# Block diagonal keys of the rope steps by four ScalarE copies, residual sums behind attention, and new order tables in an eight-core decoder kernel

## The chip, the cores and the metric

The kernel runs on the 8 cores of one Trainium2 chip, each core with its own four of 32 sequences (called streams). The cores exchange nothing. The metric is the device time of the slowest core in microseconds (us).

## The reference, cut to what matters

Each stream is 128 tokens of 128 features. A decoder layer runs three attention blocks and a mixture of experts:

```
x = layernorm(x + self_attention(x))                 # causal, 16 query heads on 4 key heads
x = layernorm(x + cross_attention(rmsnorm(x), ctx))  # 16 heads, no mask
x1 = x + rope_attention(rmsnorm(x))                  # causal, rotary, 16 query heads on 4 key heads
h = rmsnorm(x1)
out = sum over 8 experts of w_e(h) * down_e(silu(h @ w1_e.T) * (h @ w3_e.T))   # 2 largest gates count
x = layernorm(x + (x1 + out))
```

The last line adds `x` and `x1` again. The kernel forms this sum x + x1 ahead of time, as the tile `X23` (`X3` is x1, `XS[j]` is x of stream j).

## The kernel before, in words

Attention is 16 steps, numbered 0 to 15 in `ORDER`: four steps of each kind SELF, CONTEXT (keys and values of the context only), CROSS and ROPE, one for each stream. Steps 12 to 15 are the ROPE steps of streams 0 to 3; 7, 9, 10 and 11 are the CROSS steps. Each step is cut into stages, and for every engine a written table `ORDERS` lists its stages as `name.step` in the order in which the engine issues them. An engine runs its list strictly in order; semaphores hold a stage until its inputs are there. `warm` and `fill` are idle matmuls on PE.

The stages of one step n that the text needs, with the engine in brackets:

- A1 (PE, ACT): transposes the residual and copies it out to `xTs`; A2 (PE): the projections of queries, keys and values; `rotate` (DVE): the rotary embedding (L909 to L916); `high` (ACT) and `low` (DVE, L923 to L932): splits queries and keys into parts in `T3`.
- A3 (PE, then ACT): four transposes of the queries (L550) and the copy `Qs`. A3k (PE): the transpose of the keys (L557) into `kT_ps`. A3k (DVE, L940): the block diagonal keys `KD`, four blocks of 32 partitions by 128 columns, zero elsewhere, by one multiplication of 128x512 with the mask `of_block`. `k_evac` tells that KD is there.
- A4a, A4b (PE, L576 and L577; then DVE L947): scores and their row maxima, in two halves of two; they wait for `k_evac`. M1, M2 (DVE, L953 and L959): the maxima go into `T3`. A5 (PE L586, then ACT): transposes the queries with the maxima and copies them to `Qs`.
- B1a, B1b (PE L601, ACT L847): transposed scores and their exponentials `PT`; `select` (POOL, L1181): the causal zeros; B2 (PE L623, ACT): values times `PT`, copied to `OTs`.
- C1 (PE L635, DVE L968 and L972), C2 (PE L642, ACT `OnT`), C3 (PE L649, DVE): the normalised heads, the output projection and the residual. C4, C5 (DVE) and `rs_after` (POOL): statistics and their power; on a ROPE step `rs_after` ends with the sum into `X23` (L1199).
- D (DVE, L1026, `h_experts`): the normalised input of the experts. E1 (PE L694, ACT `hT_hi` L862, DVE `hT_lo` L1034): its transpose in two parts. `ahead` (PE): the first two units of the experts for streams 0 and 1 only.

The experts follow in 16 units (two for each expert): PE issues `up` (L671, L672, L675) and `down` (L721), ACT the silu, DVE the gate product and the weighing, POOL the sum `acc` (L1271). `w13_hi_chunk` (ACT) and `w13_lo_chunk` (POOL, L1211) split the weights of one expert; three such splits stand in the tables as `split_hi` and `split_lo` of steps 13 to 15. `clear` (POOL, L1221) zeroes one of the four tiles `KCD`, into whose diagonal blocks SP copies the context keys by four DMAs (L454); A4 of a CROSS step reads that tile. `KD` has two buffers, used by even and odd streams, and SELF steps write each of them before ROPE steps do.

Of the kernel before, what the change touches and what calls it, by code (L numbers as in the profile page):

```python
# [35 lines left out]
KV = 4  # L36
# [46 lines left out]
    "ACT":  # L83
# [8 lines left out]
    "DVE":  # L92
# [8 lines left out]
    "POOL":  # L101
# [35 lines left out]
def program(nc, x, xT_in, cT_in, w_self, w_crossq, w_crosskv, w_rope, w_out, bias_in, bias_out, feat_cols, tables, ident_in,  # L137
# [9 lines left out]
    with ExitStack() as ctx:  # L147
# [590 lines left out]
        def _(act):  # L738
# [99 lines left out]

            def A5(n):

                act.wait_ge(qmT_done, level(qmT_done, n))
                cp(Qs[turn(n)][:, :], bT0[:, :]).then_inc(qm_evac, 1)
# [32 lines left out]
            for stage, n in timetable("ACT", dict(  # L875
# [17 lines left out]
        def _(dve):  # L893
# [42 lines left out]
            def A3k(n):  # L936

                if kind_of(n) in (SELF, ROPE):
                    dve.wait_ge(kT_done, level(kT_done, n))
                    V.tensor_tensor(KD[turn(n)][:, :, :], rep(kT_ps, KV), of_block[:, :, :].to_broadcast([P, KV, P]), ALU.mult  # L940
                                    ).then_inc(k_evac, 1)
# [216 lines left out]
        def _(pool):  # L1158
# [31 lines left out]
            def rs_after(n):  # L1190
# [4 lines left out]
                if k == ROPE:  # L1195
# [3 lines left out]
                    G_.tensor_tensor(X23[:, cols(j)], X3[:, cols(j)], XS[j][:, :], ALU.add).then_inc(x23_done, 1)  # L1199
# [138 lines left out]
```

## Time and profile before

| | us |
|---|---|
| median of 3 runs | 142.76 (142.28 to 143.43) |
| the profiled execution | 142.82 |
| its span on the slowest core (core 5) | 141.1 |
| spans of the eight cores | 140.3 to 141.1 |
| attention, to the transpose of the last expert input | 0 to 97.4 |
| experts and final layer norm | 97.4 to 141.1 |

The profiled execution's own time is 142.82 us; 1.7 us of it lie around the span. All times in the rows below are from the start of the span. One row of a timeline is: start, length, engine, line, operation, tiles written and read, shapes, how many, and in brackets the idle time ahead of it with what ended it. An engine may start an operation before the one ahead of it has ended; the distance between two starts is then what one of them costs the engine.

### The profile page before, as it was taken

The numbers are of one execution on the slowest core, as the hardware profiler recorded it, in microseconds if no ns is written. First come the engines' busy times: TensorE is split into PE (matmuls) and PEld (weight loads), VectorE is DVE, ScalarE is ACT, GpSimd is POOL, SyncE is SP. The second block draws the span as 40 slices with busy tenths as digits, with TensorE's granted clock in tenths as the row PEclk, the third lists the DMA queues.
The fourth block names the chain that finished last, engine by engine and source line by source line (L and its number), as shares of the span: only waits on it lengthen the run. The fifth ranks groups of instructions, "written<-read, shape, count | busy, mean of one in ns | idle before, by whom it ended". The sixth has DMA issues, their size and how long they took to land.

```text
span 141.1 us, 2721 instructions; the slowest of 8 cores (140.3 to 141.1 us)
## 1 busy us (share of the span) xinstructions
PE 129.3 (92%) x907; PEld 95.3 (68%) x907; DVE 93.9 (67%) x307; ACT 82.1 (58%) x178; POOL 74.8 (53%) x129
## 2 busy tenths in 40 slices
PE   6999989999999999899989898879999999999930
PEld 2666746576767878787736453357888899889930
DVE  5057677988889598879998882464585315523692
ACT  2694878768978875975867478544834413332100
POOL 8654989595952927030747339647303365343321
PEclk9999999999999999999999999999999889999996
DMA  2656899701130000000000000000000000000002
GB/s 72 173 139 132 204 318 321 190 10 48 27 78 1 0 5 0 0 5 2 0 0 5 0 0 2 0 0 0 5 0 0 0 5 0 0 2 0 0 0 74
DMA packets 6999, 6.41 MB, mean 45 GB/s; under 512 B 1159, under 2 KB 6730, under 8 KB 6730
## 3 DMA queue, kind: packets, MB, share of 16 engines
q1 hardware_dynamic: 6552, 5.95, 15.8%
q10 hardware_dynamic: 434, 0.30, 0.7%
q8 instruction: 7, 0.11, 0.4%
q14 instruction: 6, 0.05, 0.1%
HBM read 4.93 MB, written 0.26 MB: 37 GB/s over the span
## 4 chain that ended last, share of the span: by engine, by line
PE 77%; DVE 14%; ACT 3%; issue 3%; POOLq 1%; POOL 1%; DVEq 0%
PE bank L721 9%; PE bank L577 6%; PE bank L671 6%; PE bank L675 5%; DVE negmax L947 5%; PE bank L672 5%; PE bank L623 5%; PE bank L601 5%; PE bank L576 4%; PE bank L469 4%; PE bank L635 4%; PE bank L550 4%; PE bank L513 3%; PE bank L618 3%; PE bank L586 3%
## 5 line engine op out<-in xcount | busy, mean ns | idle before, releaser
L947 DVE TENSOR_REDUCE negmax<-bank 128x4 f32<-128x512 f32 x48 | 30.8, 682 | 4.1 <-PE bank L577 3.8
L847 ACT ACTIVATE PT<-bank 128x512 f32<-128x512 f32 x48 | 26.1, 595 | 7.2 <-PE bank L601 4.1
L1181 POOL TENSOR_SCALAR_AFFINE_SELECT PT<-PT 128x512 f32<-128x512 f32 x32 | 19.6, 640 | 7.3 <-ACT PT L847 7.2
L1108 DVE TENSOR_TENSOR G<-sg,bank 128x512 f32<-128x512 f32 x16 | 11.0, 686 | 17.2 <-PE bank L675 14.5
L885 ACT ACTIVATE sg<-bank 128x512 f32<-128x512 f32 x16 | 9.5, 596 | 19.7 <-PE bank L675 19.6
L577 PE MATMUL bank<-KD,Qs 128*128 128x512 f32 x32 | 16.9, 582 | 0.0
L740 ACT ACTIVATE Qs<-bank 128x512 fp32r<-128x512 f32 x24 | 14.0, 598 | 4.4 <-PE bank L586 2.6
L721 PEld LDWEIGHTS bank<-w_f,G 128*128 128x128 f32 x128 | 15.7, 195 | 0.6
L1202 POOL TENSOR_TENSOR rs_post<-rs_post,tab 128x2 f32<-128x2 f32 x8 | 5.7, 708 | 19.4 <-DVE rs_post L1018 19.4
L721 PE MATMUL bank<-w_f,G 128*128 128x128 f32 x128 | 15.8, 279 | 0.0
L671 PE MATMUL bank<-hT_hi,w_hi 128*128 128x512 f32 (+1 forms) x36 | 14.3, 396 | 0.0
L675 PE MATMUL bank<-hT_lo,w_hi 128*128 128x512 f32 (+1 forms) x36 | 13.6, 377 | 0.0
L672 PE MATMUL bank<-hT_hi,w_lo 128*128 128x512 f32 (+1 forms) x36 | 13.5, 375 | 0.0
L1271 POOL TENSOR_TENSOR acc<-acc,yw 128x512 f32<-128x512 f32 x5 | 6.4, 1270 | 12.4 <-DVE yw L1115 12.4
L576 PE MATMUL bank<-mask_b,ident_b 128*128 128x512 bf16 x32 | 12.4, 388 | 0.0
L601 PE MATMUL bank<-Qs,KD 128*128 128x512 f32 x32 | 11.6, 438 | 0.3 <-ACT Qs L740 0.3
L1211 POOL TENSOR_TENSOR w_lo<-w_f,w_hi 128x512 fp32r<-128x512 f32 x8 | 10.3, 1286 | 2.4 <-ACT w_hi L740 2.4
L469 PE MATMUL bank<-idle_b 128*128 128x512 bf16 x29 | 9.6, 443 | 1.2 <-DVE idle_b L1052 1.2
L740 ACT ACTIVATE OTs<-bank 128x512 f32<-128x512 f32 x12 | 7.2, 599 | 5.1 <-PE bank L623 3.0
L605 PE MATMUL bank<-Qs,KCD 128*128 128x128 f32 x64 | 8.7, 278 | 0.4 <-ACT PT L847 0.3
L605 PEld LDWEIGHTS bank<-Qs,KCD 128*128 128x128 f32 x64 | 7.9, 192 | 1.5 <-ACT PT L847 1.3
L586 PEld LDWEIGHTS bank<-ident_r,T 128*128 128x128 f32 x48 | 4.8, 140 | 5.2 <-DVE T L959 5.2
(168 smaller groups left out, 281.2 us busy)
## 6 DMA issues: line engine op xcount, KB each, us to landing
w_f<-w_in SPq DMA_DIRECT2D x1, 2048.0 KB, 11.6
w_f<-w_in SPq DMA_DIRECT2D x1, 1024.0 KB, 16.5
KCD<-KC SPq DMA_DIRECT2D x16, 64.0 KB, 3.1
XLT<-xT_in SPq DMA_DIRECT2D x4, 64.0 KB, 2.9
CLT<-cT_in SPq DMA_DIRECT2D x4, 64.0 KB, 3.0
XL<-x SPq DMA_DIRECT2D x4, 64.0 KB, 3.6
out<-fin SPq DMA_DIRECT2D x4, 64.0 KB, 1.6
Wckv<-w_crosskv ACTq DMA_DIRECT2D x1, 128.0 KB, 4.0
```

The source lines that it names most:

```text
L576: mm(bS[g % 2][:, :], ident_b[:, :], mask_b[:, :, :], start=True, stop=False)
L577: mm(bS[g % 2][:, :], Qs[b][:, cols(g)], KCD[j][:, g, :, :] if k == CROSS else KD[b][:, :, :], start=k == CROSS, stop=True).then_inc(s_don ...
L601: mm(bT[c % 2][:, :], KD[b][:, c, :], Qs[b][:, :], start=True, stop=True).then_inc(st_done, 1)
L605: t = mm(bT[c % 2][:, cols(g)], KCD[stream_of(n)][:, g, c, :], Qs[b][:, cols(g)], start=True, stop=True)
L671: mm(o, w13_hi[:, c:c + P], hT_hi[:, tokens], start=True, stop=False)
L672: mm(o, w13_lo[:, c:c + P], hT_hi[:, tokens], start=False, stop=False)
L675: t = mm(o, w13_hi[:, c:c + P], hT_lo[:, tokens], start=False, stop=True)
L721: t = mm(y_of(e, j), G[(FC * e + f) % 4][:, cols(j)], w2_f[:, (e * FC + f) * P:(e * FC + f + 1) * P], start=(f == 0), stop=(f == FC - 1))
L740: return nc.scalar.activation(out_, in_, ACT.Identity if "bias" in kw else ACT.Copy, **kw)
L847: nc.scalar.activation(PT[turn(n)][c][:, :], bT[c % 2][:, :], ACT.Exp, scale=SCALE).then_inc(exp_done, 1)
L947: V.tensor_reduce(negmax[turn(n)][:, c, :], v3(bS[c % 2][:, :], P), AX.X, ALU.max, negate=True).then_inc(s_max, 1)
L1181: G_.affine_select(out=pt, in_=pt, pattern=[[0, 4], [1, P]], compare_op=ALU.is_ge, fill=0.0, base=0, channel_multiplier=-1).then_inc(causa ...
```

## The change

In ROPE steps the block diagonal keys are written by ScalarE, by four copies of 32 partitions by 128 columns each, in place of VectorE's multiplication; the zeros beside the blocks are those that the SELF steps left in the same buffers. SELF steps keep the multiplication. The sum into `X23` leaves `rs_after`; GpSimd does the four of them behind its attention stages, after the split of the weights of the fourth expert and ahead of the first `acc`. All four order tables are written anew; every stage of before is in them, and `A3k.12` to `A3k.15` go from the DVE's list to the ACT's. The diff, with the tables cut to the lines of the ROPE steps and the end (for POOL the whole table); the first `A3k` below is ScalarE's, the second condition VectorE's:

```diff
     "PE":
...
-        "A4b.11 B1b.10 C3.9 A3.12 A5.11 A1.13 B2.10 A3k.12 A2.13 B1a.11 C1.10 A4a.12 B1b.11 C2.10 A4b.12 A3.13 C3.10 "
-        "B2.11 A1.14 A3k.13 A5.12 C1.11 A2.14 B1a.12 C2.11 A4a.13 B1b.12 C3.11 A4b.13 A3.14 A1.15 B2.12 A5.13 A3k.14 "
-        "A2.15 C1.12 B1a.13 A4a.14 B1b.13 A4b.14 A3.15 C2.12 A3k.15 B2.13 A5.14 A4a.15 C3.12 B1a.14 A4b.15 C1.13 "
-        "B1b.14 A5.15 C2.13 B1a.15 B2.14 C3.13 B1b.15 C1.14 C2.14 B2.15 C3.14 E1.12 C1.15 E1.13 fill.0 C2.15 C3.15 "
-        "E1.14 ahead.14 ahead.15 E1.15 fill.1 fill.2 fill.3",
+        "A4b.11 B1b.10 C3.9 A3.12 A5.11 A1.13 B2.10 A3k.12 A2.13 B1a.11 C1.10 A4a.12 B1b.11 C2.10 A4b.12 C3.10 A3.13 "
+        "B2.11 A5.12 A1.14 A3k.13 C1.11 A2.14 B1a.12 C2.11 A4a.13 B1b.12 C3.11 A4b.13 A1.15 A3.14 A2.15 A3k.14 A5.13 "
+        "B2.12 B1a.13 A4a.14 B1b.13 A4b.14 A3.15 C1.12 A3k.15 B2.13 A5.14 A4a.15 C2.12 B1a.14 A4b.15 C3.12 B1b.14 "
+        "C1.13 A5.15 C2.13 B1a.15 B2.14 C3.13 B1b.15 C1.14 C2.14 B2.15 C3.14 E1.12 C1.15 fill.0 C2.15 E1.13 fill.1 "
+        "fill.2 C3.15 E1.14 ahead.14 fill.3 ahead.15 E1.15",
     "ACT":
...
-        "B1a.11 high.13 values.13 C2.10 B1b.11 A3.13 B2.11 A1.14 A5.12 B1a.12 C2.11 high.14 B1b.12 values.14 A3.14 "
-        "A1.15 B2.12 A5.13 B1a.13 high.15 B1b.13 A3.15 C2.12 A5.14 B2.13 B1a.14 B1b.14 values.15 A5.15 C2.13 B1a.15 "
-        "B2.14 B1b.15 C2.14 B2.15 E1.12 E1.13 C2.15 E1.14 split_hi.15 E1.15",
+        "B2.10 A3k.12 B1a.11 high.13 C2.10 B1b.11 values.13 A3.13 B2.11 A1.14 A5.12 A3k.13 B1a.12 C2.11 high.14 "
+        "values.14 B1b.12 A1.15 A3.14 A3k.14 A5.13 B1a.13 high.15 B1b.13 B2.12 A3.15 A3k.15 A5.14 C2.12 B1a.14 B2.13 "
+        "B1b.14 values.15 A5.15 C2.13 B1a.15 B2.14 B1b.15 C2.14 B2.15 E1.12 C2.15 E1.13 E1.14 split_hi.15 E1.15",
     "DVE":
...
-        "A4a.11 C1.9 rotate.12 A4b.11 low.12 M1.11 M2.11 C3.9 C4.9 C5.9 A3k.12 rotate.13 C1.10 A4a.12 low.13 A4b.12 "
-        "C3.10 M1.12 M2.12 split_gate.12 C4.10 C5.10 A3k.13 C1.11 rotate.14 A4a.13 low.14 C3.11 A4b.13 M1.13 C4.11 "
-        "M2.13 C5.11 A3k.14 rotate.15 A4a.14 low.15 C1.12 A4b.14 M1.14 M2.14 A3k.15 A4a.15 C3.12 A4b.15 M1.15 M2.15 "
-        "C4.12 C1.13 C3.13 C1.14 D.12 C4.13 C3.14 D.13 C4.14 E1.12 C1.15 E1.13 D.14 C3.15 C4.15 E1.14 D.15 E1.15",
+        "A4a.11 C1.9 rotate.12 A4b.11 low.12 M1.11 M2.11 C3.9 C4.9 C5.9 rotate.13 C1.10 A4a.12 low.13 A4b.12 M1.12 "
+        "C3.10 M2.12 C4.10 split_gate.12 C5.10 C1.11 rotate.14 A4a.13 C3.11 low.14 A4b.13 C4.11 M1.13 M2.13 C5.11 "
+        "rotate.15 A4a.14 low.15 A4b.14 C1.12 M1.14 M2.14 A4a.15 A4b.15 C3.12 M1.15 M2.15 C4.12 C1.13 C3.13 C4.13 "
+        "D.12 C1.14 C3.14 C4.14 E1.12 D.13 C1.15 D.14 E1.13 C3.15 C4.15 E1.14 D.15 E1.15",
     "POOL":
-        "xb.0 clear.17 select_a.0 select_b.0 clear.18 clear.19 select_a.1 select_b.1 rs_inner.0 xb.1 rs_after.0 xb.3 "
-        "select_a.3 select_b.3 rs_inner.1 rs_after.1 select_a.5 select_b.5 rs_inner.3 rs_after.3 rs_inner.5 xb.5 "
-        "xb.7 split_lo.13 xb.9 rs_after.5 xb.10 rs_after.7 split_lo.14 rs_after.9 rs_after.10 xb.11 select_a.12 "
-        "select_b.12 rs_after.11 select_a.13 select_b.13 select_a.14 select_b.14 rs_after.12 select_a.15 select_b.15 "
-        "rs_after.13 rs_after.14 rs_after.15 split_lo.15",
+        "xb.0 clear.17 select_a.0 select_b.0 clear.18 select_a.1 select_b.1 rs_inner.0 rs_after.0 xb.1 xb.3 "
+        "select_a.3 select_b.3 rs_inner.1 rs_after.1 select_a.5 select_b.5 rs_inner.3 rs_after.3 split_lo.13 "
+        "rs_inner.5 xb.5 clear.19 rs_after.5 split_lo.14 xb.7 xb.9 rs_after.7 xb.10 xb.11 rs_after.9 rs_after.10 "
+        "select_a.12 select_b.12 rs_after.11 select_a.13 select_b.13 select_a.14 select_b.14 rs_after.12 select_a.15 "
+        "select_b.15 rs_after.13 rs_after.14 rs_after.15 split_lo.15",
...
+            def A3k(n):
+
+                if kind_of(n) == ROPE:
+                    act.wait_ge(kT_done, level(kT_done, n))
+                    for c in range(KV):
+                        t = cp(KD[turn(n)][slot_rows(c, SLOT), c, :], kT_ps[slot_rows(c, SLOT), :])
+                    t.then_inc(k_evac, 1)
...
-                if kind_of(n) in (SELF, ROPE):
+                if kind_of(n) == SELF:
...
-                    G_.tensor_tensor(X23[:, cols(j)], X3[:, cols(j)], XS[j][:, :], ALU.add).then_inc(x23_done, 1)
                     return
...
-            pool.wait_ge(x23_done, STREAMS)
             for e in range(E - FUSED):
                 if e + EARLY_SPLIT < E:
                     w13_lo_chunk(e + EARLY_SPLIT)
+                if e == 0:
+                    for j in range(STREAMS):
+                        G_.tensor_tensor(X23[:, cols(j)], X3[:, cols(j)], XS[j][:, :], ALU.add).then_inc(x23_done, 1)
+                    pool.wait_ge(x23_done, STREAMS)
                 pool.wait_ge(yw_done, e + 1)
```

## Rows read from the trace of the kernel before

**Rows 1.** The page, the chain that ended last: shares of the span by engine.

```profile
PE 77%; DVE 14%; ACT 3%; issue 3%; POOLq 1%; POOL 1%; DVEq 0%
```

**Rows 2.** Windows: stretch and length, busy us and count by engine, clock, DMA.

```profile
75.00:80.00 5.00, 4.53 (x29) 2.40 (x27) 4.82 (x17) 3.32 (x7) 3.28 (x5) 1.00 0.01 3
```

**Rows 3.** One group by line and shape: busy us, mean ns of one, idle ahead.

```profile
L1211 POOL TENSOR_TENSOR w_lo<-w_f,w_hi 128x512 fp32r<-128x512 f32 x8 | 10.3, 1286 | 2.4 <-ACT w_hi L740 2.4
```

**Rows 4.** Timeline of ACT: two copies, one right behind the other.

```profile
67.41 0.27 ACT L740 ACTIVATE xTs<-bank 128x128 f32<-128x128 f32 x1
67.57 0.60 ACT L740 ACTIVATE Qs<-bank 128x512 fp32r<-128x512 f32 x1
```

**Rows 5.** Timeline of DVE, steps 13 to 15: the block diagonal keys.

```profile
67.49 0.69 DVE L940 TENSOR_TENSOR KD<-bank,of_block 128x512 fp32r<-128x512 f32 x1
...
74.45 0.69 DVE L940 TENSOR_TENSOR KD<-bank,of_block 128x512 fp32r<-128x512 f32 x1 [0.32 <-PE bank L557]
...
79.90 0.69 DVE L940 TENSOR_TENSOR KD<-bank,of_block 128x512 fp32r<-128x512 f32 x1
```

**Rows 6.** Timeline of PE around the same three places.

```profile
67.57 0.66 PE L635 MATMUL bank<-ident,OTs 128*128 128x128 f32 x4
...
75.02 0.73 PE L601 MATMUL bank<-Qs,KD 128*128 128x512 f32 x2
75.60 0.39 PE L576 MATMUL bank<-mask_b,ident_b 128*128 128x512 bf16 x1
...
79.42 1.06 PE L623 MATMUL bank<-PT,VG_rope 128*32 128x512 f32 x8
80.42 0.53 PE L586 MATMUL bank<-ident_r,T 128*128 128x128 f32 x4
80.79 0.39 PE L576 MATMUL bank<-mask_b,ident_b 128*128 128x512 bf16 x1
```

**Rows 7.** Timelines of POOL and DVE at 71 us, and the same DVE operation later.

```profile
71.18 1.22 POOL L1181 TENSOR_SCALAR_AFFINE_SELECT PT<-PT 128x512 f32<-128x512 f32 x2 [0.18 <-ACT PT L847]
...
71.24 0.62 DVE L932 TENSOR_TENSOR T<-ropeS,T 128x32 fp32r<-128x32 f32 x1
...
77.67 0.18 DVE L932 TENSOR_TENSOR T<-ropeS,T 128x32 fp32r<-128x32 f32 x1
```

**Rows 8.** POOL and DVE at the last expert input (D.15), and D.14 ahead of it.

```profile
94.30 0.28 DVE L1026 TENSOR_TENSOR h_experts<-X,rs_post 128x128 f32<-128x128 f32 x1
...
96.50 0.45 POOL L1199 TENSOR_TENSOR X<-X,XS 128x128 f32<-128x128 f32 x1
96.56 0.54 DVE L1026 TENSOR_TENSOR h_experts<-X,rs_post 128x128 f32<-128x128 f32 x1 [0.73 <-POOL rs_post L1198]
```

**Rows 9.** The end of attention: DVE's E1.13, PE's E1.14, router warm-up and E1.15.

```profile
94.03 0.35 DVE L1034 SCALAR_TENSOR_TENSOR hT_lo<-bank,feat,hT_hi 128x128 fp32r<-128x128 f32 x1 [0.36 <-ACT hT_hi L862]
...
94.75 0.27 PE L694 MATMUL bank<-ident,h_experts 128*128 128x128 f32 x1
...
96.33 0.61 PE L469 MATMUL bank<-idle_b 128*128 128x512 bf16 x2
...
97.36 0.33 PE L694 MATMUL bank<-ident,h_experts 128*128 128x128 f32 x1
```

**Rows 10.** POOL's first sum of the experts.

```profile
108.09 1.27 POOL L1271 TENSOR_TENSOR acc<-X,yw 128x512 f32<-128x512 f32 x1 [6.13 <-DVE yw L1115]
```

**Rows 11.** Timelines: POOL's xb.5, and PE's first read of the last KCD (A4a.11).

```profile
45.88 0.46 POOL L1172 TENSOR_TENSOR XB<-XL,b_rows 128x128 f32<-128x128 f32 x1
...
53.59 0.69 PE L577 MATMUL bank<-KCD,Qs 128*128 128x512 f32 x2
```

**Rows 12.** The tile KCD: SP's issues and POOL's clears (ns, min/median/max), DMAs to landing.

```profile
L454 SPq DMA_DIRECT2D KCD<-KC x16: 585/587/732, 15.9 to 40.6; - x16
...
L1221 POOL MEMSET KCD<- x4: 1802/1807/1811, 10.3 to 21.2; 128x2048 f32 x4
...
DMA to landing us min/median/max: 2.0/3.1/11.9
```

More of the change, by code:

```diff
@@ L873, in split_hi @@
                     w13_hi_chunk(n - (STEPS - EARLY_SPLIT))
-            for stage, n in timetable("ACT", dict(
+            for stage, n in timetable("ACT", dict(A3k=A3k,
                     cast=cast_mask, bias=bias_high, scale=scale_weights, A1=A1, fold=fold, values=values, high=high, A3=A3, split_hi=split_hi, A5=attention(A5),
```

26 rows, old and new, of the table ORDERS are left out of this document.

## The prediction

> **What bounds the kernel now.** I read the chain that ended last first, because the change takes work from one engine and gives it to another, and what counts is whose time is on that chain. PE holds 77% of it and VectorE 14%, ScalarE 3% [rows 1]. So the chain is mostly matmuls in their written order, with VectorE stepping in where a row maximum or a normalisation has to be ready. Then I read the stretch in which the keys are moved. In 5 us of the rope steps VectorE is busy 4.82 us, PE 4.53 and ScalarE 3.32 [rows 2]. Read alone, that row says that VectorE is the bound there and ScalarE has room, and the change looks like a gain of its whole 0.69 us a step. A busy share doesn't say what was late, though, so I went to the three places in the order of time: the end of the multiplication on VectorE against the moment at which PE wanted its result [rows 5, 6]. Last I read the end of attention, because the tables are changed there too and everything behind it is moved by whatever happens there [rows 8, 9].
>
> **The multiplication that leaves VectorE.** Four of them go, 0.69 us each, 2.8 us in all. In step 13 it runs from 67.49 to 68.18; VectorE's next operation is the reciprocal of C1.11, whose four transposes PE ends at 67.57 + 0.66 = 68.23. VectorE would have waited for them anyway. In step 14 it ends at 74.45 + 0.69 = 75.14; the scores that read it are issued at 75.60, behind the two matmuls of B1a.13 that start at 75.02. In step 15 it ends at 80.59; PE issues B2.13 from 79.42, the transposes of A5.14 at 80.42 and only then the scores at 80.79 [rows 5, 6]. Each has cover: 0.05, 0.46 and 0.20 us. Step 12 lies as step 13 does. So I count the removal by itself at nothing; what it gives is freedom to order the rest.
>
> **The four copies on ScalarE.** The trace has no copy of 32 partitions out of a bank. The nearest is the copy of 128x128, 0.27 us, behind which the next operation starts 0.16 us later [rows 4]. Four in a row then take 3 x 0.16 + 0.27 = 0.75 us to their end and 0.64 us of the engine. If they don't overlap (each starts in another quarter of the partitions) it is 4 x 0.27 = 1.08 us. Fewer partitions leave as many columns to walk, so I see no reason for less than 0.64. I take 0.75, since the row is the same engine, source and column count; against VectorE's 0.69 the result is 0.06 us later from the same start, 0.4 us at the upper end. Cover: in step 15 the copies can start when the keys' transpose is done, which PE issues just ahead of B2.13's 79.42 (done at some 79.5), and end by 80.3 (80.6 at the upper end), ahead of the 80.79 at which PE comes to the scores. In step 13 they stand between the copy of the queries (A5.12) and the exponentials of B1a.12, which wait for two PE matmuls meanwhile: 0.64 us fits to within 0.1, and the upper end costs 0.4. In step 14 the copies are queued ahead of A5.13's copy, which B1a.13 waits for; they cost nothing if the keys' transpose comes by the time that M2.13 is ready, and up to 0.64 otherwise. The new PE list puts A3k.14 ahead of A5.13 and moves A1.15 and A2.15 up, so I take nothing. Together: 0, bounds 0 and +1.2.
>
> **The order of the rope steps.** One row stands out: the last operation of low.14 takes 0.62 us where the same one of step 15 takes 0.18. Beside it GpSimd runs two causal selects, 0.61 us each, from 71.18; VectorE's operation starts at 71.24 and ends at 71.86, as the first select has just ended [rows 7]. It reads two tiles from SBUF, and GpSimd's select held something that it needs. The Trainium skill has the rule, in "SBUF — State Buffer", section "SBUF: two separate sides": a VectorE operation with two SBUF inputs and a GpSimd operation that reads SBUF exclude each other, and whoever starts first keeps the port for its whole instruction. By that rule the wait is the whole rest of the select, and the trace agrees: 0.44 us. For this change the rule is bad news, as the text on the end of attention works out from rows.
>
> In the new tables `values.14` goes ahead of B1b.12 on ScalarE, so those exponentials and the selects behind them come some 0.3 us later (a small copy), and C3.11 goes ahead of low.14 on VectorE (0.2 us). By my walk through the four lists the operation then starts at about 71.45 and the select at 71.5: it gets through, by less than 0.1 us. It also lets A4b.13, M2.13 and A5.13 come 0.4 us earlier. Behind it, B2.12 (1.0 us of PE) now stands between A5.13 and B1a.13 and would cost 0.3, but C1.12 goes behind A4b.14 on VectorE and gives that back. I take -0.4 us; the bounds are +0.4 (still caught, and B2.12 counts) and -0.9 (the 0.44 of the stall, and the 0.46 us between the keys' end and the scores' issue in step 14, both whole).
>
> **The earlier tables.** The lists up to step 11 hold the same work. `clear.19` no longer holds select_a.1; it goes behind xb.5. I find places that gain and lose 0.1 to 0.4 us each and PE, whose matmuls are the same, closing most of them: 0, bounds -0.5 and +0.5. The moved clear has four DMAs behind it: xb.5 ends at 45.88 + 0.46 = 46.3, the clear at 48.1, four issues of 0.59 us on SP end at 50.5, and landing takes 2.0 to 3.1 us from an issue, so the last is there at 51.9 to 53.0. PE first reads that tile at 53.59 [rows 11, 12]. It holds with 0.6 us at the worse end; SP has nothing else queued behind but the output. On GpSimd, rs_after.5 is queued behind the clear and xb.7 behind a split, neither wanted at once.
>
> **The end of attention.** Two things happen here, both against the change. First, the sums. Each is 0.45 us [rows 8]; behind attention four of them take 1.8 us, ahead of the first `acc`, where GpSimd stands idle for 6.13 us [rows 10]: no cost. What they hold up of VectorE's gating (0.45 us an operation at most) lies in the same 6 us; without that room 1.8 us would be the price. But where the last sum goes, split_lo.15 moves up behind rs_after.15. In the trace the sum starts at 96.50 and D.15, which waits for the power, at 96.56; D.15 takes 0.54 us in place of 0.28 because the sum was first [rows 8]. The split takes 1.286 us [rows 3]. If it starts at 96.50 it holds D.15 until 97.79, and D.15 ends about 0.15 later, 97.95 in place of 97.10. The last transpose was at 97.36, so it moves to some 98.0: +0.6. The bounds: 0 if ScalarE's high half comes too late for the split to be first, +0.85 if nothing of it is covered.
>
> Second, E1.13 moves behind C2.15. Its low part was at 94.03 to 94.38 and let E1.14 start at 94.75, then `ahead`, and from 96.33 two idle matmuls and six router matmuls until 97.36 [rows 9]. With E1.13's transpose behind C2.15 and its ScalarE part behind `OnT`, the low part ends at about 95.0, E1.14 starts 0.3 later, and fill.3 adds a fifth of a us: the last transpose at about 97.85 by PE's own queue. That runs beside the first delay, so the later of the two counts: +0.6, bounds 0 and +0.85. Each us here is a us at the end, as the experts behind it are PE's matmuls back to back.
>
> **The sum.** Against the profiled execution's 142.82: 0 (keys) + 0 (copies) - 0.4 (rope order) + 0 (earlier) + 0.6 (end) = 143.0. That execution lies 0.06 over the median of 142.76, so the median to expect is 143.0 as well.
>
> **Rivals.** (1) VectorE is the bound after all: with 4.82 of 5 us busy [rows 2], every 0.69 us taken from it comes back through the next maximum. "Perfetto Trace Analysis" of the Trainium skill, section "Optimizing Scalar/DVE Operations", says it as a rule: where VectorE is saturated, moving work to ScalarE may pay. The gain would be 4 x 0.69 = 2.8, and with +0.6 at the end it is 140.6. Against it stand the covers above. (2) Slower: the selects catch `low`. The place is the last operation of low.14 and low.15 and the two small steps M1.14, M2.14, the price 0.44 to 0.61 each, the point at which it decides is a select starting before L932. With low.14 still caught the -0.4 is lost and 0.4 of B2.12 comes in, and two further catches add 1.2: 142.8 + 0.4 + 1.2 + 0.6 = 145.0; with one, 144.4. It speaks for it that my margins are under 0.1 us, against it that low.15 got through at 77.67 in the trace. (3) The end doesn't suffer: D.15 comes before the split and E1.13 in time: 142.82 - 0.4 = 142.4.
>
> **How the numbers follow.** The forecast has a chance of 0.44, rival (1) 0.19, (2) 0.17, (3) 0.20. The first and the last lie within 1% of 142.76 (about what a measurement of this kernel can tell from no change), but their bounds (-0.9, +1.2) reach a little over it. Faster by over 1%: 0.19 + 0.02 = 0.21; slower: 0.17 + 0.02 = 0.19; the rest 0.60. The range goes down to 141.2, three quarters of the way to rival (1), and up to 144.4, rival (2) with one catch; about half of either rival's chance, 0.18 in all, stays outside.
>
> **What would show it.** Four copies on ScalarE 0.16 us apart and 0.75 in all (else the second cost is wrong); the scores of steps 13 to 15 not waiting for `KD`; the last operation of low.14 at 0.18 (else the -0.4 is wrong); D.15 of more than 1 us beside split_lo.15 and the last transpose 0.5 to 0.7 behind where the rope steps would put it; the four sums ending before the first `acc`. I would be wrong by over 1% if the rope steps are shorter by 2 us, or if the selects fall on three VectorE operations.

## The result, and the profile after

| | median us (runs) | ratio to before, 95% interval |
|---|---|---|
| before | 142.52 (4) | |
| after | 145.56 (4) | 1.0203 (1.0148 to 1.0258) |
| after, run again (c0) | 145.74 (4) | 1.0139 (1.0063 to 1.0216) |

The forecast was 143.0 us with a range of 141.2 to 144.4. By the ratios the change is slower by 1.4 to 2.0%; the median of 145.56 lies outside the range. A core on which a load comes late can make a run count as disturbed, and the ratios leave such runs out; that is why some kernels below have a median and no ratio.

Start with the spans of the cores. In the profiled execution of after (146.86 us):

```profile
core 5: 141.9 us, clock 0.989
core 6: 142.4 us, clock 0.992
core 7: 145.1 us, clock 0.986
```

Cores 0 to 3 are at 141.8 to 141.9, core 4 at 142.1. Cores 0 to 3 of before were at 140.3 to 140.4. So there are two losses: some 1.5 us on every core, and 3.2 us more on one core, which sets the time. They have different causes.

**The loss of every core.** I follow PE's stages in both traces, core by core. From the second transposes of the queries (A5.1, 19.6 us) to the last (A5.15) before takes 65.30 to 65.40 us on all cores, after 65.78 to 65.87: +0.45. From there to the last transpose of the expert inputs (E1.15) it is 12.41 to 12.43 against 13.23 to 13.30: +0.85. With some 0.15 ahead of A5.1 that is the 1.5 us. All line numbers behind the new function are higher by 7 to 10.

The stretch of [rows 2], then timelines of core 5. They answer to [rows 4 to 10]; the first fourteen are the rope steps, the others the end:

```profile
75.00:80.00 5.00, 4.70 (x29) 2.52 (x21) 3.95 (x12) 4.21 (x8) 3.32 (x6) 1.00 0.01 2
```

```profile
67.91 0.28 ACT L740 ACTIVATE xTs<-bank 128x128 f32<-128x128 f32 x1
68.08 0.59 ACT L740 ACTIVATE Qs<-bank 128x512 fp32r<-128x512 f32 x1
68.56 1.09 ACT L740 ACTIVATE KD<-bank 32x128 fp32r<-32x128 f32 x4
69.68 1.09 ACT L855 ACTIVATE PT<-bank 128x512 f32<-128x512 f32 x2
...
69.71 0.39 PE L576 MATMUL bank<-mask_b,ident_b 128*128 128x512 bf16 x1
...
72.00 0.18 DVE L940 TENSOR_TENSOR T<-ropeS,T 128x32 fp32r<-128x32 f32 x1
...
72.16 1.22 POOL L1189 TENSOR_SCALAR_AFFINE_SELECT PT<-PT 128x512 f32<-128x512 f32 x2 [0.58 <-ACT PT L855]
...
73.87 1.11 ACT L740 ACTIVATE KD<-bank 32x128 fp32r<-32x128 f32 x4 [0.37 <-PE bank L557]
75.00 0.60 ACT L740 ACTIVATE Qs<-bank 128x512 fp32r<-128x512 f32 x1
...
73.95 0.53 PE L586 MATMUL bank<-ident_r,T 128*128 128x128 f32 x4
74.41 1.06 PE L623 MATMUL bank<-PT,VG_rope 128*32 128x512 f32 x8
75.65 0.73 PE L601 MATMUL bank<-Qs,KD 128*128 128x512 f32 x2 [0.17 <-ACT Qs L740]
...
75.14 0.38 DVE L917 SCALAR_TENSOR_TENSOR rope<-bank,rs_post,tab 128x160 f32<-128x160 f32 x1 [0.90 <-POOL rs_post L1209]
...
95.88 0.30 PE L694 MATMUL bank<-ident,h_experts 128*128 128x128 f32 x1 [0.25 <-DVE hT_lo L1042]
...
97.21 1.28 POOL L1218 TENSOR_TENSOR w_lo<-w_f,w_hi 128x512 fp32r<-128x512 f32 x1
...
97.28 1.36 DVE L1034 TENSOR_TENSOR h_experts<-X,rs_post 128x128 f32<-128x128 f32 x1 [0.31 <-POOL rs_post L1206]
...
98.91 0.33 PE L694 MATMUL bank<-ident,h_experts 128*128 128x128 f32 x1
...
103.40 1.72 POOL L1275 TENSOR_TENSOR X<-X,XS 128x128 f32<-128x128 f32 x4
109.70 1.27 POOL L1281 TENSOR_TENSOR acc<-X,yw 128x512 f32<-128x512 f32 x1 [4.59 <-DVE yw L1123]
```

VectorE's busy time in the stretch fell from 4.82 to 3.95 us, ScalarE's rose from 3.32 to 4.21, and PE gained nothing by it. What VectorE saved became a wait: ahead of rotate.15 it idles 0.90 us for GpSimd's `rs_post` and starts at 75.14, where before started it at 75.06. The four copies take 1.09 and 1.11 us, and what follows them on ScalarE starts only when they have ended; elsewhere in the same rows it starts 0.11 us ahead of the end (68.08 + 0.59 against 68.56). Counted from A5.1 (medians of the eight cores), B1a.12 comes 0.30 us later than in before and the scores of step 13 0.48 later: step 13's copies end at 68.56 + 1.09 = 69.65 and these scores start at 69.71, where before had them at 69.06. So the loss of the rope steps is there by step 13. In step 14 the copies wait for the keys' transpose and stand ahead of the copy of A5.13, whose matmuls PE ended at 74.5; that copy starts at 75.00, and PE has B1a.13 at 75.65 where before had it at 75.02 [rows 6]. PE waits only 0.17 us there, as B2.12 now fills the time, and counted from A5.1 B1a.13 is 0.43 late, no more than step 13 was; A5.15 is 0.46 late. The stall of low.14 is gone: 0.18 us, in place of the 0.62 of [rows 7]. At the end D.15 takes 1.36 us beside the split, against 0.54 in [rows 8], and the last transpose comes at 98.91 against 97.36 [rows 9]. The four sums end at 105.1, ahead of the first `acc`, where GpSimd still idles 4.59 us [rows 10].

**The loss of one core.** Core 7, VectorE's fold of the biases (one sum into `b_rows`) and PE's first transposed scores (B1a.0) and second A5:

```profile
17.16 0.29 DVE L1058 TENSOR_TENSOR b_rows<-bank,b_rows 128x128 f32<-128x128 f32 x1 [3.38 <-DMA gate_f<-gate_in]
...
17.60 0.71 PE L601 MATMUL bank<-Qs,KD 128*128 128x512 f32 x2 [2.36 <-DVE b_rows L1058]
...
22.38 0.54 PE L586 MATMUL bank<-ident_r,T 128*128 128x128 f32 x4 [0.42 <-DVE T L967]
```

The fold waits for one semaphore that five loads share; the last of them, the gate's 4 KB, landed 7.0 us after its issue, against 2.9 to 4.9 on the other cores. PE waited 2.36 us, and A5.1 came at 22.38 in place of 19.78. That is 2.6 us, and the core still has them at E1.15 (101.51 against 98.91); its other 0.6 us arise behind attention, where its granted clock had a mean of 0.83 from 115 to 120 us and core 5's was 1.00.

### The profile page after: what moved, and what is told of

Read it like the earlier page. It is cut to its first block, busy times and chain, and to the rows that moved or that the text cites. A ratio compares the mean times of both kernels' runs of the same rounds, so it can differ in the third digit from the quotient of the medians.

```text
span 145.1 us, 2733 instructions; the slowest of 8 cores (141.8 to 145.1 us)
## 1 busy us (share of the span) xinstructions
PE 131.1 (90%) x907; PEld 95.4 (66%) x907; DVE 92.0 (63%) x303; ACT 86.4 (59%) x194; POOL 74.9 (52%) x129
## 4 chain that ended last, share of the span: by engine, by line
PE 64%; DVE 12%; ACT 7%; SPq 6%; DMA 5%; issue 4%; POOLq 1%; POOL 0%; DVEq 0%
PE bank L721 9%; PE bank L671 6%; PE bank L675 5%; PE bank L672 5%; PE bank L623 5%; DVE negmax L955 5%; DMA gate_f<-gate_in 5%; PE bank L577 4%; PE bank L601 4%; PE bank L635 3%; PE bank L550 3%; PE bank L618 3%; PE bank L576 3%; PE bank L605 2%; ACT PT L855 2%
## 5 line engine op out<-in xcount | busy, mean ns | idle before, releaser
L1189 POOL TENSOR_SCALAR_AFFINE_SELECT PT<-PT 128x512 f32<-128x512 f32 x32 | 19.6, 639 | 10.3 <-ACT PT L855 10.2
L601 PEld LDWEIGHTS bank<-Qs,KD 128*128 128x128 f32 x32 | 5.3, 189 | 5.1 <-issue 2.7
```

Source lines behind the costliest of these rows:

```text
L601: mm(bT[c % 2][:, :], KD[b][:, c, :], Qs[b][:, :], start=True, stop=True).then_inc(st_done, 1)
L1189: G_.affine_select(out=pt, in_=pt, pattern=[[0, 4], [1, P]], compare_op=ALU.is_ge, fill=0.0, base=0, channel_multiplier=-1).then_inc(causa ...
```

## The experiments

The distances A5.1 to A5.15 and A5.15 to E1.15 are the same on all cores of a kernel to within some 0.1 us, whatever its loads do; so they are the measure for the steady loss, and a median is one only where no core is late. Side by side with the kernel before ran c0, c1, c2 and c4, then c3, c5, c6 and c7, then c8 to c10, then d1 to d3; medians of different groups are from different rounds.

| kernel | median us | ratio (interval) | A5.1 to A5.15 | A5.15 to E1.15 |
|---|---|---|---|---|
| before (profiled) | 142.82 | | 65.35 | 12.42 |
| after (profiled) | 146.86 | | 65.8 | 13.25 |
| c1 copies only | 143.36 | 1.0057 (1.0033 to 1.0081) | 65.97 | 12.42 |
| c2 keys on VectorE | 144.84 | 1.0166 (1.0102 to 1.0229) | 66.1 | 13.27 |
| c3 sums only | 143.08 | 1.0015 (0.9972 to 1.0057) | 65.35 | 13.03 |
| c4 end as before | 145.51 | none | 65.8 | 13.06 |
| c5 full height | 146.25 | none | 66.25 | 12.42 |
| c6 same quarter | 143.17 (one run) | | 65.8 | 12.42 |
| c7 own wait | 143.70 | 1.0064 (1.0038 to 1.0090) | 65.8 | 13.25 |
| c8 before, own wait | 142.36 | 0.9981 (0.9957 to 1.0005) | 65.33 | 12.42 |
| c9 end mended | 143.00 | 1.0032 (1.0004 to 1.0059) | 65.83 | 12.45 |
| c10 after, same quarter | 143.94 (one run) | | 66.0 | 13.24 |

**c0, the changed kernel again.**

> The changed kernel unaltered, run again to see what of its 3.0 us stands. In its trace the undisturbed cores lose 1.55 us up to the last transpose of the expert input (0.1 before the rope steps, 0.6 in them, 0.85 at their end). The rest of the loss, 1.5 us, lay on one core whose last early load (gate_f) landed 7.0 us after its issue in place of 3 to 5. Theory 1 (the new tables have less room for a late load): the median is again 2 us or more over before, and in each run one or two cores are 1 us or more over the others. Theory 2 (the late load was chance): the median is 1.4 to 1.7 over before and the cores lie within 1 us.

Measured: 145.74 us, and the same picture: most cores at 141.3 to 142.4; three of the four runs have one or two cores at 143.3 to 145.0, the fourth has none and took 143.78. Both losses came again.

**c1, the copies alone**, in the order tables of before.

```diff
-  DVE: ... C5.9 A3k.12 rotate.13 ... C5.10 A3k.13 C1.11 ... M2.14 A3k.15 A4a.15
+  ACT: ... B2.10 A3k.12 B1a.11 ... A5.12 A3k.13 B1a.12 ... A5.13 A3k.14 B1a.13 ... A3.15 A3k.15 C2.12
```

> Before, with the block diagonal keys of the rope steps by four ScalarE copies and nothing else changed. Theory 1 (four copies that start in four quarters of the partitions don't overlap: 1.1 us to their end and 1.1 us of ScalarE): steps 13 and 14 lose 0.3 to 0.7 us between them, the kernel +0.3 to +0.7 us. Theory 2 (the copies are hidden, the loss of the rope steps is the new order): 0, and not over 0.1 at the last transpose.

Measured: +0.62 us up to A5.15, the end as before. On core 2:

```profile
71.58 0.18 DVE L940 TENSOR_TENSOR T<-ropeS,T 128x32 fp32r<-128x32 f32 x1
...
71.77 1.22 POOL L1189 TENSOR_SCALAR_AFFINE_SELECT PT<-PT 128x512 f32<-128x512 f32 x2 [0.40 <-ACT PT L855]
...
75.10 1.09 ACT L740 ACTIVATE KD<-bank 32x128 fp32r<-32x128 f32 x4
...
76.25 0.39 PE L576 MATMUL bank<-mask_b,ident_b 128*128 128x512 bf16 x1 [0.25 <-ACT KD L740]
```

The scores of step 14 wait for the copies. And the stall of low.14 is gone here too, though the order is the old one: the copies hold B1b.12's exponentials back, so the select comes 0.2 us behind VectorE's operation. A5.12 is 0.30 us late, from the copies of step 12; A5.13 is 0.21 late: the freed stall, less what the copies of step 13 cost, gave back 0.1 us. Step 14 then adds 0.4.

**c2, the changed kernel with the keys on VectorE.**

```diff
-  ACT: A3k.12 ... A3k.15 (four copies each)
+  DVE: ... C5.9 A3k.12 rotate.13 ... C5.10 A3k.13 C1.11 ... C5.11 A3k.14 rotate.15 ... M2.14 A3k.15 A4a.15
```

> The changed kernel with the four multiplications back on VectorE, at the places in its list that they had before; the tables otherwise new. Theory 1 (the copies are the loss in the rope steps): the transposes of A5.15 come 0.3 to 0.8 us earlier than in the changed kernel (0.67 late there on core 5), the end as late behind them as there, the kernel some 0.5 us faster than the changed one. Theory 2 (the new order of the rope steps is the loss): A5.15 as late as in the changed kernel or later, by up to 1.2 us.

Measured: 66.1 us up to A5.15, 0.3 more than with the copies. Without the copies ahead of them the exponentials come early, and the stall is back in the new order (core 3):

```profile
71.87 1.24 POOL L1181 TENSOR_SCALAR_AFFINE_SELECT PT<-PT 128x512 f32<-128x512 f32 x2 [0.96 <-ACT PT L847]
...
71.95 0.61 DVE L932 TENSOR_TENSOR T<-ropeS,T 128x32 fp32r<-128x32 f32 x1
```

So the new order costs 0.75 us by itself, the copies 0.62 by themselves, and both together 0.45: each mends a little of what the other does.

**c6 and c5, why the copies take 1.1 us.** c6 is c1 with all four copies on the first quarter (the keys of the other three blocks are left out); in c5 each copy covers all partitions and scales by a column of the mask.

```diff
-  cp(KD[turn(n)][slot_rows(c, SLOT), c, :], kT_ps[slot_rows(c, SLOT), :])
+  cp(KD[turn(n)][slot_rows(0, SLOT), c, :], kT_ps[slot_rows(0, SLOT), :])        # c6
+  cp(KD[turn(n)][:, c, :], kT_ps, scale=of_block[:, c, :])                       # c5
```

> As c1, but all four copies read the first quarter of the bank's partitions and write the first quarter of KD, so that the keys of the other three blocks are left out. It asks why four copies of 32 partitions don't overlap. If it is the change of quarter from one copy to the next: 0.16 us apart, 0.75 us in all. If it is the 32 partitions, or four copies into one tile: 0.27 us apart, 1.10 us as in c1.

> The kernel before with the four copies on ScalarE as in c1, but each copy takes all 128 partitions of the bank and multiplies by a column of the block mask, so that every copy starts at the same partition; the result is the same keys. Theory 1 (the copies cost because their starts are 0.27 us apart): four full copies go 0.16 us apart like the two in the profile of before, 0.75 us in all in place of 1.10, the scores of step 14 no longer wait for KD (0.25 us in c1), and of c1's +0.65 us at the last transposes of the queries at most 0.2 is left. The order low.14 may be caught by the select again (0.4 us), as the exponentials come earlier. Rival (a copy costs by its reader, not by its partitions): 1.1 us again and the same +0.65.

Measured, c6 on core 0:

```profile
74.90 0.73 ACT L740 ACTIVATE KD<-bank 32x128 fp32r<-32x128 f32 x4
75.59 1.08 ACT L855 ACTIVATE PT<-bank 128x512 f32<-128x512 f32 x2
...
77.72 1.22 POOL L1189 TENSOR_SCALAR_AFFINE_SELECT PT<-PT 128x512 f32<-128x512 f32 x2 [0.23 <-ACT PT L855]
...
77.77 0.64 DVE L940 TENSOR_TENSOR T<-ropeS,T 128x32 fp32r<-128x32 f32 x1
```

0.73 us for four: 0.16 apart, the prediction's lower end. So it is the change of quarter that keeps copies apart (0.27 us, each whole); whether that of the tile read or of the tile written does it, no run separates. The Trainium skill says this of another engine: in "VectorE: DVE Perf Modes", section "Two Vector instructions with no wait between them", an instruction whose operands start in another quarter of the partitions than those of the one ahead begins only when that one has ended. c1 against c6 shows ScalarE doing the same. With the cheap copies the scores of step 14 no longer wait and A5.13 is within 0.05 us of before's time. Still 0.44 us is lost, all in step 15: VectorE reaches the last operation of low.15 at 77.77 on this core, as in before, but the select, at 77.78 there, comes at 77.72, and the operation takes 0.64 us in place of 0.18. c5 missed its expectation: a full copy with a scale takes 0.38 us, not 0.27, four take 1.15, the scores wait 0.3 us again and low.15 is caught (0.62).

**c10, the changed kernel with copies of the price that I had assumed** (c7 below, with the edit of c6, and the same keys left out).

> The kernel c7 where all four copies read and write the first quarter, as in c6, so that the keys of the other three blocks are left out; the copies then take the 0.74 us that the prediction assumed. It asks whether the prediction's -0.4 us for the rope order would have come with copies of that price. By the prediction: the last operation of low.14 goes through at 0.18 us, and the last transposes of the queries (A5.15) come 65.0 us behind those of A5.1, in place of 65.35 in before and 65.8 in the changed kernel. Rival (the stall goes only because the slow copies hold the exponentials back): low.14 takes 0.6 us again, and the distance is 65.5 to 65.9.

Measured: 66.0 us, the rival's. On core 5:

```profile
69.64 1.31 POOL L1192 TENSOR_SCALAR_AFFINE_SELECT PT<-PT 128x512 f32<-128x512 f32 x2 [0.35 <-ACT PT L858]
...
69.70 0.76 DVE L927 TENSOR_TENSOR ropeS<-rope 128x160 f32<-128x160 f32 x1
...
71.91 1.24 POOL L1192 TENSOR_SCALAR_AFFINE_SELECT PT<-PT 128x512 f32<-128x512 f32 x2 [0.96 <-ACT PT L858]
...
71.99 0.61 DVE L943 TENSOR_TENSOR T<-ropeS,T 128x32 fp32r<-128x32 f32 x1
```

The stall's end in the changed kernel is a gift of its slow copies. With the copies at 0.74 us two operations are caught, on all eight cores of c10 and of c2: first the last one of rotate.14, by 0.06 us (0.76 us, in after 0.32), then low.14, by 0.08. VectorE has no idle time between the two, and ScalarE's high.14 waits 0.35 us for rotate.14 as well, so the first catch moves low.14 and its select together; whether low.14 would get through without it, no run shows. PE waits four times between 71 and 74.4 (0.18 to 0.29 us). Counted from A5.1, c10 is still level with before at the scores of step 13 and 0.63 us late at B1a.13: what the new order loses, it loses between these two.

**c3 and c4, the end.** c3 is the kernel before with the sums moved; c4 the changed kernel with the end's order of before.

```diff
-  rs_after: ... X23[j] = X3[j] + XS[j]                    # c3
+  behind the attention stages: the four sums              # c3
-  PE: ... C1.15 fill.0 C2.15 E1.13 fill.1 fill.2 C3.15 E1.14 ahead.14 fill.3 ahead.15 E1.15     # c4
+  PE: ... C1.15 E1.13 fill.0 C2.15 C3.15 E1.14 ahead.14 ahead.15 E1.15 fill.1 fill.2 fill.3     # c4
```

> The kernel before, where only the four sums of the residual go behind attention; all orders are those of before. Theory (split_lo.15 takes the place of the last sum and holds D.15): D.15 takes about 1.3 us in place of 0.54, the last transpose of the expert inputs comes 0.6 us later against the last transposes of the queries (12.42 us between the two in before, 13.0 here), and the kernel is 0.6 us slower, ratio 1.004. Rival (the end's loss comes from the new order of E1.13 and the idle matmuls): D.15 as before, 12.4 us between the two, ratio 1.000.

> The changed kernel with the order of before from C3.14 on for PE, ScalarE and VectorE; the sums stay behind attention, so split_lo.15 still follows the last power at once. Theory 1 (two delays side by side, each nearly enough alone): D.15 still takes over 1.2 us and the last transpose comes 0.1 to 0.35 us earlier than in the changed kernel. Theory 2 (the loss at the end is PE's order alone): D.15 is hidden and the last transpose comes 0.85 us earlier.

c3 on core 1:

```profile
96.65 1.26 POOL L1210 TENSOR_TENSOR w_lo<-w_f,w_hi 128x512 fp32r<-128x512 f32 x1
...
96.72 1.34 DVE L1026 TENSOR_TENSOR h_experts<-X,rs_post 128x128 f32<-128x128 f32 x1 [0.72 <-POOL rs_post L1198]
...
98.12 0.33 PE L694 MATMUL bank<-ident,h_experts 128*128 128x128 f32 x1 [0.46 <-DVE h_experts L1026]
```

Up to E1.14 c3 stands as before; at E1.15 it is 0.61 us later, PE waiting 0.46 for D.15. The ratio (1.0015, interval down to 0.9972) can't tell so little; the stages can. c4 has the same 13.06, so the new order of E1.13 and `fill` adds the last 0.2 us. In after, PE no longer waits for D.15: its own queue is the later one (98.91, no idle ahead of it).

**c7 and c8, a wait of its own for what the fold needs**, in the changed kernel and in before.

```diff
-  W_MORE = 16 * 5        # b_rows, tab, b_cross, Wout, gate_f
+  W_MORE, W_LATE = 16 * 3, 16 * 2
-  sp.dma_start(gate_f ...).then_inc(w_more, 16)        # and Wout
+  sp.dma_start(gate_f ...).then_inc(w_late, 16)        # waited for in the first CROSS C3, and in split_gate
```

> The changed kernel, where the fold of the biases and GpSimd's first step no longer wait for the output weights and the gate, which get a semaphore of their own that is waited for where they are read (first cross step, split_gate). Theory (the median's last 1.5 us come from single cores whose early loads land late, and the new order has 0.6 us less room for that): the fold is at 14.2 us or earlier on every core, no core's second query transposes (A5.1) are more than 0.3 us behind the others, all cores lie within 0.7 us of each other, and the median is 143.9 us, ratio 1.010. Rival (the late cores have another cause): cores of 143 to 145 us as often as in the changed kernel, median 145 or more, ratio 1.02.

> The kernel before, with the wait of the fold and of GpSimd's first step narrowed as in c7; nothing else is changed. Theory (late early loads lift single cores of before too, but less often, since it has 0.6 us more room): the fold at 14.2 us or earlier, cores of 139.7 to 141.0 in every run, a median of 142.3, ratio 0.997. Rival (before doesn't suffer from them at all): ratio 1.000. As c7 came to 1.0064 of before, the changes of rope steps and end alone are then 1.009 of this kernel.

c7: 12 runs of 143.59 to 144.07; in them all cores lie at 140.9 to 142.3, though gate loads took up to 5.8 us in the profile. The late cores are gone, and with them 1.9 us of the median (145.56 less 143.70, in different rounds), more than the steady loss. c8: 12 runs of 142.11 to 142.97, ratio 0.9981, which is no sure gain. But before suffers from the same wait: of its 23 runs beside c8, 8 took 143.59 to 148.69 us. In 24 of the 59 runs of before beside c0 to c10 a core was 1 us or more over the median of the eight, in 6 of the 8 runs of after (c0 among them), in none of the 24 of c7 and c8. The fold still came at 15.07 on one of its cores, where a load that it does need was late. c7 less c8 is 1.34 us, 0.9%: the steady loss, without late loads.

**d1 to d3, why after suffers more for the same late load.** The gate's load is issued behind three others, so that the fold is late on purpose. In before PE's list has A3.2 (the next step's transposes) ahead of B1a.0, which waits for the fold's bank; in after it is behind. d3 is after with that one place put back, on PE and ScalarE.

```diff
-  sp.dma_start(gate_f ...)
   for j in range(1, STREAMS): sp.dma_start(XL[j] ...)
+  sp.dma_start(gate_f ...)                             # d1 (before), d2 (after), d3
-  PE: A4a.1 B1a.0 A3.2 A2.4        ACT: B1a.0 A3.2     # d3
+  PE: A4a.1 A3.2 B1a.0 A2.4        ACT: A3.2 B1a.0     # d3
```

> The kernel before, where the gate's load is issued behind the three remaining input rows, some 1.8 us later, so that the fold (which waits for it) is late on every core, at about 15 to 17 us. It measures the room of the old order: how far A5.1 (19.6 us when nothing is late) moves for how late a fold. From the cores so far: no delay up to a fold at 15.1, then 1:1 (15.7 gives 20.2, 16.5 gives 21.0).

> The changed kernel with the same later issue. Theory (the new PE list has B1a.0, which waits for the fold, ahead of A3.2, so the fold holds the next step's transposes too): delay from a fold at 14.6 on, and for the same fold A5.1 comes 0.6 to 0.8 us later than in the kernel before (15.7 gives 20.9, 16.5 gives 21.7). Rival (the new order has no less room; its late cores were chance): the same A5.1 for the same fold as in the kernel before, within 0.2 us.

> The changed kernel with the same later issue, and A3.2 ahead of B1a.0 again on PE and ScalarE, as in the kernel before; nothing else of the order is changed. Theory (that one place took the room): A5.1 for a given fold is that of the kernel before, within 0.2 us. Rival (the room was lost elsewhere, on VectorE or GpSimd): still 0.6 us or more later than before at the same fold.

Fold and A5.1 on one core each of d1, d2 and d3:

```profile
15.88 0.29 DVE L1050 TENSOR_TENSOR b_rows<-bank,b_rows 128x128 f32<-128x128 f32 x1 [2.09 <-DMA gate_f<-gate_in]
...
20.39 0.54 PE L586 MATMUL bank<-ident_r,T 128*128 128x128 f32 x4
```

```profile
15.56 0.29 DVE L1058 TENSOR_TENSOR b_rows<-bank,b_rows 128x128 f32<-128x128 f32 x1 [1.83 <-DMA gate_f<-gate_in]
...
20.77 0.53 PE L586 MATMUL bank<-ident_r,T 128*128 128x128 f32 x4 [0.41 <-DVE T L967]
```

```profile
15.80 0.29 DVE L1058 TENSOR_TENSOR b_rows<-bank,b_rows 128x128 f32<-128x128 f32 x1 [2.02 <-DMA gate_f<-gate_in]
...
20.32 0.54 PE L586 MATMUL bank<-ident_r,T 128*128 128x128 f32 x4
```

A5.1 comes 4.51 to 4.53 us behind a late fold in the old order, 5.21 to 5.24 in the new, and 4.52 to 4.54 with the one place put back (on cores whose clock stayed at full speed). The change took 0.70 us of room, all of it at that place. How much of c7's 1.9 us goes back to these 0.70 was not measured: with the place put back d3's one run was no faster than d2's better one. Executions took 146.15, 147.17 to 150.37 and 147.31 us.

**c9, the end mended**: c7 with c4's order, and split_lo.15 waiting for D.15.

```diff
+  split_lo.15: pool.wait_ge(h_done, STREAMS)
```

> The kernel c7 with the end's orders of before (E1.13 ahead of C2.15), and with split_lo.15 on GpSimd waiting for D.15; the four sums stay behind attention and the copies on ScalarE. Theory (the end's loss is these two and nothing else): D.15 takes 0.28 us, 12.4 us lie between the last transposes of the queries and of the expert inputs in place of 13.27, the kernel gains 0.85 us on c7: 142.9 us, ratio to before 1.000, the rest over before being the rope steps' 0.45. Rival (split_lo.15 is needed early, or something else is late behind E1.13): 13 us between the two, or the same length later, ratio 1.006.

On core 5:

```profile
97.24 0.29 DVE L1037 TENSOR_TENSOR h_experts<-X,rs_post 128x128 f32<-128x128 f32 x1 [0.73 <-POOL rs_post L1209]
...
97.61 1.27 POOL L1221 TENSOR_TENSOR w_lo<-w_f,w_hi 128x512 fp32r<-128x512 f32 x1 [0.40 <-DVE h_experts L1037]
...
98.03 0.33 PE L697 MATMUL bank<-ident,h_experts 128*128 128x128 f32 x1
```

D.15 is at 0.29 us and the end at 12.45, before's. Median 143.00, 0.70 us under c7: the end's loss is those two and nothing else, and the sums themselves cost nothing. What is left over c8 (0.64 us) is the rope steps' 0.5 and the start's 0.15. By its ratio no kernel of this study beats before by more than the measurement is uncertain; c8 comes nearest, and it is rid of before's long runs.

## Why the prediction was wrong

- **Keys leaving VectorE, 0.** Right as a cover: c6 is level with before up to A5.13, within 0.05 us. Rival (1) fell; VectorE's 0.9 us of freed time in the stretch of [rows 2] bought nothing, as rotate.15 waits for GpSimd instead.
- **The four copies, 0.75 us and no cost.** Wrong. I had both ends, 0.75 and 1.08, and took the lower because one row [rows 4] showed two copies 0.16 us apart. Those two start at the same partition; the four don't. They take 1.10 us, and by themselves they cost 0.62 (c1), inside the bound of 1.2 that I kept. I had named 0.4 for step 13 at the upper end; at the copies of step 12, which make A5.12 0.30 late in c1, I had not looked at all.
- **The rope order, -0.4.** This step failed. The stall of 0.44 us did go, but I booked its whole length. PE's wait ahead of A5.13 in before, the most that the trace shows it could give back, was 0.23 us on core 5 (`73.80 0.53 PE L586 MATMUL bank<-ident_r,T 128*128 128x128 f32 x4 [0.23 <-DVE T L959]`). From the scores of step 13 to B1a.13 after gained 0.05 us on before. The stall went not because of the order (c10 and c2 catch it again) but because slow copies held the exponentials back; that the last operation of rotate.14 would be caught first, I had missed. With the stall still caught and B2.12 ahead of B1a.13 my upper bound was +0.4; c2 measured 0.75. Both terms together were -0.4 and measured +0.45. Rival (2)'s mechanism, selects catching `low` by under 0.1 us, did occur, in c2, c5, c6 and c10, but not in after itself; that its 145.0 lies near the measured 145.56 is chance.
- **The earlier tables, 0 within 0.5.** The steady part measured 0.15. This step failed too, and it is what took the time out of the range: I put nothing for late loads, and they are 1.9 us of the median (without them, c7's 143.70 lies inside the range). What I didn't look at was room: which PE instruction waits for a load, and what the new list puts behind it. The new list took 0.70 us of room, which decides nothing on a quiet core; before has late loads as well, so the 1.9 us are not all the new list's doing, and its share stays open. The last KCD loads, which I did work out there, cost nothing: PE doesn't wait ahead of its first read of that tile (of their row I had left out the longest landing, 11.9 us).
- **The end, +0.6.** The mechanism was right, D.15 held for the whole split (+0.61 in c3, predicted 0.6). The second delay, PE's own queue behind E1.13's new place, was sized 0.5 and is 0.85; it was the later one. +0.85 was the upper bound. Rival (3) fell.
- The sums behind attention cost nothing, as said.

By terms, from c8 as the kernel before without late loads: 142.36 + 0.45 + 0.85 + 0.15 = 143.8, where c7 measured 143.70. The forecast had +0.2 for the 1.45, and nothing for the 1.9 us of late loads between c7 and the median of 145.56. So the miss of 2.6 us is 1.9 of late loads, 0.85 of copies and rope order, 0.25 of the end and 0.15 of the start, less 0.46 by which c8 lies under the 142.82 that I started from; the sum agrees to 0.1.

## What to carry to other kernels

A stall's length is not its worth: book only what the bounding engine waits for it, and ask what made it go. A row that prices an instruction holds for that row's operands: two copies from the same partition overlap, four from different quarters don't. Where a list is reordered, look at each instruction that waits for a load and at what now queues behind it, and give each load's reader a wait for that load alone; the time is that of the core whose load comes last (a core 1 us or more behind in 6 of 8 runs of after).

## What the runs showed that I had not expected

- ScalarE copies of 32 partitions start 0.16 us apart in one quarter and 0.27 us apart when each starts in another (c6 against c1); in after the operation behind the four quarters starts only when they have ended (75.00 against 73.87 + 1.11).
- One 4 KB load took 2.9 to 7.0 us from issue to landing on the eight cores of one execution.
- A wait of that kind can cost twice. On core 4 of d1 PE had no instruction from 15.1 to 18.3 us. Its granted clock stayed at 1.00 (2.4 GHz) up to 18 us and stood at 0.50 (1.2 GHz) from 19 to 21, when it was busy again. Windows of that core (PE's busy time first, the clock third from the end):

```profile
17.00:18.00 1.00, 0.00 (x0) 0.00 (x0) 0.12 (x1) 0.00 (x0) 0.00 (x0) 1.00 0.98 279
...
19.00:20.00 1.00, 1.00 (x5) 0.81 (x3) 0.67 (x2) 0.88 (x2) 1.00 (x1) 0.50 0.92 279
```

A5.1 came 5.84 us behind the fold there, against 4.52 where the clock held. The length of the wait alone does not decide this: PE of d2's core 6 waited 3.20 us and kept its clock at 1.00, that of d2's core 4 waited 1.78 and stood at 0.50 from 19 to 21 us.
